# A depthwise convolution of four taps, moved from VectorE into the input projection as accumulating matmuls

## The chip, the cores and the metric

The kernel runs on one core of a Trainium2 chip. The metric is the device time of one execution in microseconds. Engines are named as in the profile: PE is TensorE's matmul (PEld its weight load), DVE is VectorE, ACT is ScalarE, POOL is GpSimd, SP is SyncE, which here only issues DMAs.

## What is computed

The input x is 8 batches of 1024 tokens of 128 features, all in float32. Two blocks follow each other. The first is a state-space block, and the change lies in its head:

```python
x = layernorm(x)
xz = x @ W_in.T                         # 128 -> 512
xi, z = split(xz)                       # 256 each
xc = depthwise_conv(xi, conv_w)         # 4 taps back in time, per channel, zeros before token 0
u  = silu(xc + conv_b)
bc = u @ W_x.T; Bm, Cm = split(bc)      # 16 states each
delta = softplus(u @ W_dt.T + b_dt)
h[t] = exp(delta[t] * A) * h[t-1] + u[t] * delta[t] * Bm[t];  y[t] = h[t] . Cm[t]
x1 = x + ((y + u * D) * silu(z)) @ W_out.T
```

The second is a mixture of experts on layernorm(x1): one shared expert, and the best 3 of 15 routed experts for each token, weighted by the softmax of the router.

## The kernel before

The program is in two parts. The **first part** goes over the 8 batches, one batch per step, software-pipelined: in one step stand the head of batch n = b + 1 ("front"), the scan and gating of batch b ("back"), and the output projection, second layernorm, router and dispatch of batch m = b - 1 ("route"). A prologue does the front of batch 0, steps 0 to 8 follow; steps 2, 3 and 4, 5 are a hardware loop of two iterations. The dispatch writes each token's row to the slots of its experts in DRAM: for each batch, 24 indirect DMAs issued by GpSimd (`dispatch`, L493), which need the slot numbers that DVE counts (`slots`, `PU`, L932). The **second part** goes over 208 tiles of 128 rows of the sorted tokens, one expert's weights each, and then adds up each token's results. It starts when the last dispatch has landed.

Nothing schedules the program at run time but semaphores: each engine runs its own list of instructions in the order in which its `step` function writes them. Two banks of PSUM, WD[0] and WD[1] (1024 columns each), are shared by all large results. `SLOT` says which bank a result uses and `release` which semaphore frees it: xnt, xi0, z0, ua, x2t, lg in bank 0, and out, xi1, z1, ub, lv, y0, y1 in bank 1.

The head of a batch, with XN the normalised x:
- PE `p1` (L1110) transposes XN to channels by tokens, ACT `front` (L558) copies it to XT in SBUF.
- PE `inner` (L1119) multiplies with W_in, in four groups of 128 output channels, xi0, xi1, z0 and z1; a group is two matmuls of 512 columns. In float32 the profile shows each matmul as two records.
- ACT `taps` (L565) writes the current token's tap and the bias to CA; DVE `conv` (L764) adds the three earlier taps, each one pass over 1023, 1022 or 1021 tokens with the projection read from PSUM. ACT `silus` (L578) makes U of CA, and (L582) ZS of z.
- PE `p2` (L1129) multiplies U with W_dt and W_x and (L1136) transposes U. DVE `tok_a`, `tok_b` and `facs` compute delta and the factors of the scan, PE `p3` (L1145) and ACT `expo` stand between them.

In a step these pieces are interleaved with the others. PE: `p1`, xi0, output projection of m (`outp`, L1231), xi1, the ranks for the slots (L1222), the state sums of b (`states`, L1158), z0, z1, `p2`, then the scan of b (`levels`, `ys`). ACT: `front`, `taps`, `hb` (L571, the copy of the state sums to HB), `silus`, and the rest. DVE: conv of xi0, residual and second layernorm statistics of m (`x1`, L867, `ln2`), conv of xi1, `slots`, `ln2_apply`, `tok_a`, layernorm statistics of the batch after next, `merge`, `tok_b`, `ln_apply` (XN, L755), `facs`, then gating and splits; the last are the gating of b, L816 and L823, for which the output projection in the next step waits. GpSimd: RS for `ln2`, eight dispatches of the batch before, RS for `ln`, the sums ACC (L479, L481), 16 dispatches, then the masks DG and QM.

Of the kernel before, what the change touches and what calls it, by code (L numbers as in the profile page):

```python
# [127 lines left out]
def build(nc, d, out):  # L128
    ctx, first, second = ExitStack(), ExitStack(), ExitStack()
    with ctx:  # L130
# [8 lines left out]
        def sem(name):  # L139
# [9 lines left out]
        XN = sb("XN", [P, C, P]); XT = sb("XT", [P, L]); CA = sb("CA", [P, EH, L])  # L149
# [10 lines left out]
        w_in = sb("w_in", [P, 2 * E]); conv_w = sb("conv_w", [P, EH, 4]); conv_b = sb("conv_b", [P, EH])  # L160
# [70 lines left out]
        (a_k, a_xt, a_c0, a_z, a_u, a_hb, a_ut, a_sp, a_ln, a_ke, a_e, a_h, a_m) = [  # L231
            sem("act_" + s) for s in "const xt c0 z u hb ut sp ln ke e hi mid".split()]
        (v_k, v_ln, v_ve, v_conv, v_ab, v_g, v_m0, v_w, v_x, v_r, v_l, v_m, v_gate, v_x1, v_c) = [
            sem("dve_" + s) for s in "const ln var conv ab g m0 w x rest lo merge gate x1 chain".split()]
# [315 lines left out]
        def _(a):  # L550
# [3 lines left out]
            def front(n):  # L554

                a.wait_ge(p_xnt, n.at(1, 1))
                wait(a, p_z, n.at(2, 0))
                a.activation(XT[:], WD[SLOT["xnt"]][:], ACT.Copy).then_inc(a_xt, 1)  # L558

            def taps(n):  # L560

                for h in range(EH):
                    a.wait_ge(p_xi, n.at(2, h + 1))
                    wait(a, a_u, n.at(2, 0))
                    a.activation(CA[:, h], WD[SLOT[f"xi{h}"]][:], ACT.Identity, scale=conv_w[:, h, 3:4], bias=conv_b[:, h:h + 1]).then_inc(a_c0, 1)  # L565
# [7 lines left out]
            def silus(n):  # L573

                for h in range(EH):
                    a.wait_ge(v_conv, n.at(2, h + 1))
                    wait(a, p_out, n.at(1, -1))
                    a.activation(U[n.par][:, h], CA[:, h], ACT.Silu).then_inc(a_u, 1)  # L578
# [59 lines left out]
            def prologue(b):  # L638
                front(b); taps(b); silus(b); soft(b); ut(b); expo(b); split(b); middle(b)
# [16 lines left out]
            def step(b):  # L656
# [8 lines left out]
                if front_:  # L665
                    taps(n)
# [55 lines left out]
        def _(v):  # L722
# [687 lines left out]
```

## Time and profile before

| | |
|---|---|
| timed runs | 1001.33 us median of 3 (999.98 to 1002.79) |
| span of the profiled execution | 1002.3 us (its own time is not given apart from the span) |
| PE busy | 719.4 us, 72%, 4976 records |
| DVE busy | 640.9 us, 64% |
| ACT busy | 419.4 us, 42% |
| POOL busy | 590.1 us, 59% |
| L1119, the input projection | 72.9 us in 128 records, 706 ns each |
| L764, the three earlier taps | 61.3 us in 48 operations, 1281 ns each |
| L493, dispatch | 202.4 us in 192, idle before them 59.7 |
| mean granted clock of PE | 0.886 |

"Granted clock" is the share of full speed that PE was allowed: 1.0 is 2.4 GHz and 0.5 is 1.2 GHz, and there are only these two levels; a value between is a mean over a stretch. Busy time of an instruction group is what its instructions took, not what they cost the program. The chain that ended last is by its lines 18% L493, 9% and 5% GpSimd's work in the second part, 26% "issue" (time in which an engine waited for nothing that the profile shows), and 2% each L764 and L1119.

### The profile page before, as it was taken

The page shows a single profiled execution, that of the slowest core. Times are in us where ns is not written, and L with a number is a line of the kernel's source. Part 1 is how long each engine was busy: PE and PEld are TensorE (multiplying, and loading weights), DVE is VectorE, ACT ScalarE, POOL GpSimd, SP SyncE. Part 2 cuts the span into 40 slices and gives each one's busy share as a digit, 9 for nine tenths or more (in the row PEclk, how much of TensorE's full clock was granted, in tenths as well). Part 3 has the DMA queues.
Part 4 walks back from the last instruction along what each step waited for, and adds up shares of the span by engine and source line. Part 5 has one row for each costly group of instructions (what it writes and reads, how often), then busy time and mean ns, then how long its engine had stood idle before and what let it go on. Part 6 is the DMA issues. An engine that isn't in the chain of part 4 may idle for free.

```text
span 1002.3 us, 20863 instructions
## 1 busy us (share of the span) xinstructions
PE 719.4 (72%) x4976; PEld 581.9 (58%) x4976; DVE 640.9 (64%) x2027; ACT 419.4 (42%) x1109; POOL 590.1 (59%) x694
## 2 busy tenths in 40 slices
PE   2664766787877668686636866877777877778992
PEld 1443546565565555556625556776767767666771
DVE  2654876788877888967544723555555555552788
ACT  1542152342523315251103424666666666665440
POOL 0100322077682846756667774888888888887221
PEclk9877886788987889897768887999999999999996
DMA  6064460927466292655941322333333233335996
GB/s 160 0 99 68 84 125 17 150 75 130 90 157 102 79 146 75 147 88 145 288 163 43 117 66 73 96 85 90 91 86 88 84 92 89 89 99 152 308 301 183
DMA packets 141750, 115.79 MB, mean 116 GB/s; under 512 B 16350, under 2 KB 131683, under 8 KB 141570
## 3 DMA queue, kind: packets, MB, share of 16 engines
q1 hardware_dynamic: 128898, 89.88, 39.7%
q0 software_dynamic: 12800, 25.30, 8.3%
q8 instruction: 22, 0.36, 0.2%
q14 instruction: 30, 0.25, 0.1%
HBM read 66.96 MB, written 49.20 MB: 116 GB/s over the span
## 4 chain that ended last, share of the span: by engine, by line
POOL 38%; issue 26%; DVE 11%; PE 8%; DMA 8%; SPq 4%; POOLq 2%; ACT 2%; DVEq 0%; ACTq 0%
POOL dslot L493 18%; POOL dy L534 9%; POOL gtp L533 5%; DMA XL<-in_x_dram 3%; DVE OQ L1077 3%; DMA out_dram<-OQ 2%; DVE CA L764 2%; PE WD L1119 2%; POOL ACC L481 1%; POOL ACC L479 1%; PE PM L1333 1%; PE WD L1145 1%; SPq L288 1%; SPq L419 1%; DMA dq<-PTQ 1%
## 5 line engine op out<-in xcount | busy, mean ns | idle before, releaser
L493 POOL DMA_INDIRECT dslot<-XW,PU x192 | 202.4, 1054 | 59.7 <-issue 59.7
L534 POOL DMA_INDIRECT dy<-YT,ID x208 | 210.6, 1012 | 36.3 <-POOL gtp L533 28.0
L1046 DVE COPY WS<-WE 128x642 f32 x208 | 115.1, 553 | 117.6 <-issue 93.8
L1333 PE MATMUL PM<-WS,HT 128*128 128x128 f32 x832 | 127.4, 276 | 0.0
L1333 PEld LDWEIGHTS PM<-WS,HT 128*128 128x128 f32 x832 | 110.0, 193 | 0.2
L695 ACT ACTIVATE XTT<-WD 128x128 f32<-128x128 f32 x208 | 57.7, 278 | 119.6 <-PE WD L1317 109.4
L1119 PE MATMUL WD<-XT,w_in 128*128 128x512 f32 x128 | 72.9, 706 | 41.9 <-DVE X L867 17.8
L1052 DVE TENSOR_TENSOR YT<-PM,WS 128x128 f32<-128x128 f32 x208 | 59.1, 284 | 45.4 <-PE PM L1333 43.4
L1325 PE MATMUL WD<-XTT,WS 128*128 128x128 f32 x416 | 68.4, 288 | 26.6 <-ACT XTT L695 25.2
L1194 PE MATMUL WD<-MT,UT 128*128 128x128 f32 x256 | 63.5, 338 | 32.0 <-issue 21.9
L764 DVE SCALAR_TENSOR_TENSOR CA<-WD,conv_w,CA 128x1023 f32<-128x1023 f32 (+2 forms) x48 | 61.3, 1281 | 34.5 <-ACT CA L565 27.0
L1325 PEld LDWEIGHTS WD<-XTT,WS 128*128 128x128 f32 x416 | 55.1, 193 | 38.1 <-ACT XTT L695 34.3
L1194 PEld LDWEIGHTS WD<-MT,UT 128*128 128x128 f32 x256 | 51.1, 248 | 35.2 <-issue 26.9
L1119 PEld LDWEIGHTS WD<-XT,w_in 128*128 128x128 f32 x128 | 25.7, 215 | 72.8 <-issue 21.7
L1317 PE MATMUL WD<-ident,XS 128*128 128x128 f32 x208 | 57.6, 277 | 13.9 <-DMA XS<-dslot 13.9
L702 ACT ACTIVATE HT<-WD,WS 128x128 f32<-128x128 f32 x208 | 64.7, 365 | 5.6 <-issue 5.0
L1247 PEld LDWEIGHTS PA<-SW,HS 128*128 128x128 f32 x512 | 59.4, 192 | 10.2 <-issue 8.1
L533 POOL TENSOR_TENSOR gtp<-mh 1x1 f32<-1x1 f32 x208 | 55.6, 267 | 13.7 <-DVE YT L1052 11.0
L1247 PE MATMUL PA<-SW,HS 128*128 128x128 f32 x512 | 60.0, 275 | 2.8 <-ACT YSH L654 1.6
L1195 PE MATMUL WD<-QM,HB 128*128 128x128 f32 x256 | 60.7, 327 | 0.0
L453 POOL TENSOR_TENSOR RS<-VE,mhalf 128x8 f32<-128x8 f32 x8 | 13.4, 1675 | 80.3 <-DVE VE L748 80.2
L1325 PE MATMUL PA<-XTT,WS 128*128 128x128 f32 x208 | 36.2, 297 | 34.2 <-ACT HT L702 16.2
(163 smaller groups left out, 1568.1 us busy)
## 6 DMA issues: line engine op xcount, KB each, us to landing
XS<-dslot SPq DMA_DIRECT2D x208, 64.5 KB, 1.9
YQ<-dy SPq DMA_DIRECT2D x48, 256.0 KB, 4.6
XK<-dk SPq DMA_DIRECT2D x48, 224.0 KB, 9.2
dk<-PT SPq DMA_DIRECT2D x8, 672.0 KB, 3.3
XQ<-dq SPq DMA_DIRECT2D x48, 112.0 KB, 9.8
WE<-in_we_dram SPq DMA_DIRECT2D x1, 4815.0 KB
XL<-in_x_dram SPq DMA_DIRECT2D x8, 512.0 KB, 15.0
XR<-in_x_dram SPq DMA_DIRECT2D x8, 512.0 KB, 16.1
```

The lines of the kernel that those rows point to most:

```text
L493: g.indirect_dma_start(dslot.ap(), bass.IndirectOffsetOnAxis(ap=PU[:, k, t:t + 1], axis=0), XW[:, k, t, :], None).then_inc(d_sc, 16)
L533: g.tensor_tensor(gtp[:, 2:3], mh1[:], mh1[:], ALU.add).then_inc(g_s, 1)
L534: g.indirect_dma_start(dy.ap(), bass.IndirectOffsetOnAxis(ap=ID[j.c % UN][:, 0:1], axis=0), YT[j.c % UN][:], None, bounds_check=TOPK * TOK ...
L702: x = a.activation(HT[j.c % 4][:, h], h_slot(j, h), ACT.Gelu, bias=WS[j.c % UN][:, F + h:F + h + 1])
L764: x = v.scalar_tensor_tensor(CA[:, h, j:], ps[:, 0:L - j], conv_w[:, h, k:k + 1], CA[:, h, j:], ALU.mult, ALU.add)
L1046: v.tensor_copy(WS[j.c % UN][:], WE[:, e]).then_inc(v_ws, 1)
L1119: x = t.matmul(ps[:, k * 512:(k + 1) * 512], w_in[:, m * P:(m + 1) * P], XT[:, k * 512:(k + 1) * 512], start=True, stop=True)
L1194: t.matmul(o, UT[b.par][:, c, h * P:(h + 1) * P], MT[k][:, cc], start=True, stop=False)
L1195: x = t.matmul(o, HB[:, h * P:(h + 1) * P], QM[b.par][:, c], start=False, stop=True)
L1247: x = t.matmul(PA[:, c], HS[q.c % 2][:, f, c * P:(c + 1) * P], SW2[:, f], start=(f == 0), stop=(f == FS // P - 1))
L1325: x = t.matmul(h_slot(j, h), WS[j.c % UN][:, h * P:(h + 1) * P], XTT[j.c % 4][:], start=True, stop=True)
L1333: x = t.matmul(o_slot(j), HT[j.c % 4][:, h], WS[j.c % UN][:, F + FH + P + h * P:F + FH + P + (h + 1) * P], start=(h == 0), stop=(h == FH - 1))
```

## The change

The convolution is linear and per channel, so tap k of it can be applied to the weights: the projection of the tokens shifted by 3 - k with W_in scaled by that tap. The kernel now makes WC, four copies of the xi half of W_in, each scaled with one tap (one DVE multiply in `constants`; conv_w comes as a constant of 128 x 4 x 256 values, 512 KB, where it had 4 KB). XT gets three zero columns in front. The groups xi0 and xi1 become, for each half of 512 columns, four matmuls that accumulate in PSUM, over XT shifted by 0 to 3 columns. `taps` and `conv` and the tile CA are gone; ACT's silu reads the PSUM bank with the bias. The banks of xi0 and xi1 are freed by the silus. PE's first wait on the DVE constants is for all eight of them.

```diff
-        XN = sb("XN", [P, C, P]); XT = sb("XT", [P, L]); CA = sb("CA", [P, EH, L])
+        XN = sb("XN", [P, C, P]); XT = sb("XT", [P, 3 + L]); WC = sb("WC", [P, 4, E])
...
-                a.activation(XT[:], WD[SLOT["xnt"]][:], ACT.Copy).then_inc(a_xt, 1)
-
-            def taps(n):
-
-                for h in range(EH):
-                    a.wait_ge(p_xi, n.at(2, h + 1))
-                    wait(a, a_u, n.at(2, 0))
-                    a.activation(CA[:, h], WD[SLOT[f"xi{h}"]][:], ACT.Identity, scale=conv_w[:, h, 3:4], bias=conv_b[:, h:h + 1]).then_inc(a_c0, 1)
+                a.activation(XT[:, 3:], WD[SLOT["xnt"]][:], ACT.Copy).then_inc(a_xt, 1)
...
                 for h in range(EH):
-                    a.wait_ge(v_conv, n.at(2, h + 1))
+                    a.wait_ge(p_xi, n.at(2, h + 1))
                     wait(a, p_out, n.at(1, -1))
-                    a.activation(U[n.par][:, h], CA[:, h], ACT.Silu).then_inc(a_u, 1)
+                    a.activation(U[n.par][:, h], WD[SLOT[f"xi{h}"]][:], ACT.Silu, bias=conv_b[:, h:h + 1]).then_inc(a_u, 1)
...
                 if front_:
                     front(n)
-                if front_:
-                    taps(n)
                 if back:
                     hb(b)
...
-            def conv(n, h):
-
-                ps = WD[SLOT[f"xi{h}"]]
-                v.wait_ge(a_c0, n.at(2, h + 1))
-                for k in (2, 1, 0):
-                    j = 3 - k
-                    x = v.scalar_tensor_tensor(CA[:, h, j:], ps[:, 0:L - j], conv_w[:, h, k:k + 1], CA[:, h, j:], ALU.mult, ALU.add)
-                    if k:
-                        link(x)
-                x.then_inc(v_conv, 1)
...
-                v.wait_ge(v_k, 6)
+                v.memset(XT[:, 0:3], 0.0).then_inc(v_k, 1)
+                v.tensor_tensor(WC[:], w_in[:, 0:E].unsqueeze(1).broadcast_to([P, 4, E]), conv_w[:], ALU.mult).then_inc(v_k, 1)
+                v.wait_ge(v_k, 8)
...
-                if front:
-                    conv(n, 0)
                 if route:
                     x1(m, SLOT["out"])
                     ln2(m)
-                if front:
-                    conv(n, 1)
...
-            t.wait_ge(v_k, 3)
-
-
-            release = {"xnt": (a_xt, 1, 1), "xi0": (v_conv, 2, 1), "xi1": (v_conv, 2, 2), "z0": (a_z, 2, 1), "z1": (a_z, 2, 2),
+            t.wait_ge(v_k, 8)
+
+
+            release = {"xnt": (a_xt, 1, 1), "xi0": (a_u, 2, 1), "xi1": (a_u, 2, 2), "z0": (a_z, 2, 1), "z1": (a_z, 2, 2),
...
                     for k in range(2):
-                        x = t.matmul(ps[:, k * 512:(k + 1) * 512], w_in[:, m * P:(m + 1) * P], XT[:, k * 512:(k + 1) * 512], start=True, stop=True)
+                        if m < 2:
+                            for tap in range(4):
+                                x = t.matmul(ps[:, k * 512:(k + 1) * 512], WC[:, tap, m * P:(m + 1) * P], XT[:, k * 512 + tap:k * 512 + tap + 512], start=(tap == 0), stop=(tap == 3))
+                        else:
+                            x = t.matmul(ps[:, k * 512:(k + 1) * 512], w_in[:, m * P:(m + 1) * P], XT[:, 3 + k * 512:3 + (k + 1) * 512], start=True, stop=True)
                     x.then_inc(p_xi if m < 2 else p_z, 1)
```

PE's list in step 1, from the transposes of XN to those of U, before:

```order
L1110 MATMUL WD0<-ident,XN 128x128 x8
L1119 MATMUL WD0<-XT,w_in 128x512 x2
L1231 MATMUL WD1<-w_out,U0 128x128 x16
L1119 MATMUL WD1<-XT,w_in 128x512 x2
L1158 MATMUL SM<-UT1,W 128x256 x7
L1119 MATMUL WD0<-XT,w_in 128x512 x2
L1119 MATMUL WD1<-XT,w_in 128x512 x2
L1129 MATMUL SM<-w_bcd,U0 128x48 x16
```

and of the change, where L1099 is xi and L1101 is z:

```order
L1088 MATMUL WD0<-ident,XN 128x128 x8
L1099 MATMUL WD0<-XT,WC 128x512 x8
L1213 MATMUL WD1<-w_out,U0 128x128 x16
L1099 MATMUL WD1<-XT,WC 128x512 x8
L1140 MATMUL SM<-UT1,W 128x256 x7
L1101 MATMUL WD0<-XT,w_in 128x512 x2
L1101 MATMUL WD1<-XT,w_in 128x512 x2
L1111 MATMUL SM<-w_bcd,U0 128x48 x16
```

No group has moved, but xi0 and xi1 have eight matmuls where they had two.

ACT's list in step 1, from the copy to XT on, before:

```order
L558 ACTIVATE XT<-WD 128x1024
L565 ACTIVATE CA<-WD,conv_b,conv_w 128x1024 x2
L571 ACTIVATE HB<-SM 128x256
L578 ACT_TABLE_LOAD
L578 ACTIVATE U<-CA 128x1024 x2
L582 ACTIVATE ZS<-WD 128x1024 x2
```

and of the change, where L564 is HB, L571 the silu of xi and L575 that of z:

```order
L558 ACTIVATE XT<-WD 128x1024
L564 ACTIVATE HB<-SM 128x256
L571 ACT_TABLE_LOAD
L571 ACTIVATE U<-WD,conv_b 128x1024 x2
L575 ACTIVATE ZS<-WD 128x1024 x2
```

The taps stood between XT and HB; now nothing does.

## Rows read from the trace of the kernel before

**Rows 1.** waits of DVE from 470 to 606 us, then the timeline at three places

```profile
DVE BT L931 <- DMA dslot<-XW,PU: 16.7, 3, 10.2
...
486.36 0.18 DVE L932 CAST PU<-PF 128x24 uint32<-128x24 f32 x1 [0.23 <-issue]
...
486.61 0.24 POOL L490 TENSOR_TENSOR gtp<-mh 1x1 f32<-1x1 f32 x1 [2.34 <-DVE PU L932]
...
604.64 2.56 SPq L401 DMA_DIRECT2D XS<-dslot  x3
```

**Rows 2.** windows, operations on CA alone: length, DVE, ACT, clock, DMA share, GB/s

```profile
112.20:131.00 18.80, 7.69 (x6) 4.42 (x4) 0.91 0.95 149
...
179.10:200.30 21.20, 7.69 (x6) 4.41 (x4) 0.82 1.08 144
...
238.30:257.60 19.30, 7.69 (x6) 4.41 (x4) 0.91 1.08 138
...
293.80:319.50 25.70, 7.69 (x6) 4.41 (x4) 0.80 0.90 130
...
357.30:380.20 22.90, 7.68 (x6) 4.41 (x4) 0.93 1.03 142
...
417.60:435.20 17.60, 7.69 (x6) 4.41 (x4) 1.00 1.06 131
```

**Rows 3.** timeline of step 3: start, length, engine, line, operation, count, [idle before]

```profile
238.33 1.96 PE L1119 MATMUL WD<-XT,w_in 128*128 128x512 f32 x4 [1.21 <-ACT XT L558]
...
239.38 1.22 DVE L823 TENSOR_TENSOR U<-U,ZS 128x1024 f32<-128x1024 f32 x1
...
240.76 3.81 PE L1231 MATMUL WD<-w_out,U 128*128 128x128 f32 x32 [0.47 <-DVE U L823]
...
241.56 3.92 DVE L764 SCALAR_TENSOR_TENSOR CA<-WD,conv_w,CA 128x1023 f32<-128x1023 f32 x3 [0.95 <-ACT CA L565]
...
245.40 1.21 DVE L867 TENSOR_TENSOR X<-WD,XR 128x1024 f32<-128x1024 f32 x1
...
249.73 4.06 PE L1158 MATMUL SM<-UT,W 128*128 128x256 f32 x14
...
253.63 3.60 PE L1119 MATMUL WD<-XT,w_in 128*128 128x512 f32 x8
...
253.83 0.38 ACT L571 ACTIVATE HB<-SM 128x256 f32<-128x256 f32 x1 [3.50 <-PE SM L1158]
...
255.53 2.00 ACT L578 ACTIVATE U<-CA 128x1024 f32<-128x1024 f32 x2
...
257.58 3.77 PE L1129 MATMUL SM<-w_bcd,U 128*128 128x48 f32 x32 [0.35 <-ACT U L578]
```

**Rows 4.** timeline, two groups of PE at other places

```profile
307.62 3.78 PE L1119 MATMUL WD<-XT,w_in 128*128 128x512 f32 x4 [7.58 <-DVE X L867]
...
428.24 3.19 PE L1158 MATMUL SM<-UT,W 128*128 128x256 f32 x14
```

**Rows 5.** a window, two pieces of the chain of waits, two rows of DVE's timeline

```profile
10.00:12.00 2.00, 0.00 (x0) 0.00 (x0) 0.00 (x0) 0.00 (x0) 0.00 (x0) 1.00 0.32 53
...
19.25 3.73 PE WD L1119 x4
...
35.83 3.88 PE SM L1129 x32
...
83.62 1.64 DVE L741 BATCH_NORM_STATS2 ST<-XL 128x6 f32<-128x128 f32 x8 [8.54 <-DMA XL<-in_x_dram]
...
137.27 1.64 DVE L741 BATCH_NORM_STATS2 ST<-XL 128x6 f32<-128x128 f32 x8 [1.73 <-DMA XL<-in_x_dram]
```

**Rows 6.** timeline of DVE in the prologue, step 1 and step 3

```profile
13.82 2.14 DVE L755 TENSOR_SCALAR XN<-XL,MV,RS 128x128 f32<-128x128 f32 x8
...
143.84 2.38 DVE L803 TENSOR_TENSOR GG<-DEL,aneg 128x128 f32<-128x128 f32 x1
...
270.12 6.17 DVE L755 TENSOR_SCALAR XN<-XL,MV,RS 128x128 f32<-128x128 f32 x8 [0.78 <-POOL RS L453]
```

More of the change, by code:

```diff
@@ L159, in build @@
         msk = sb("msk", [P, 4, CG, HALF]); rowmask = sb("rowmask", [P, C])
-        w_in = sb("w_in", [P, 2 * E]); conv_w = sb("conv_w", [P, EH, 4]); conv_b = sb("conv_b", [P, EH])
+        w_in = sb("w_in", [P, 2 * E]); conv_w = sb("conv_w", [P, 4, E]); conv_b = sb("conv_b", [P, EH])
         w_bcd = sb("w_bcd", [P, EH, 3 * N]); bdt = sb("bdt", [P, N]); alog = sb("alog", [P, N]); aneg = sb("aneg", [P, N])
@@ L230, in build @@
             sem("pe_" + s) for s in "xnt xi z bcd ut dec lv hb a m y out".split()]
[L231 to L234, printed above, removed]
+        (a_k, a_xt, a_z, a_u, a_hb, a_ut, a_sp, a_ln, a_ke, a_e, a_h, a_m) = [
+            sem("act_" + s) for s in "const xt z u hb ut sp ln ke e hi mid".split()]
+        (v_k, v_ln, v_ve, v_ab, v_g, v_m0, v_w, v_x, v_r, v_l, v_m, v_gate, v_x1, v_c) = [
+            sem("dve_" + s) for s in "const ln var ab g m0 w x rest lo merge gate x1 chain".split()]
         g_rs, g_dg, g_qm, g_c = [sem("pool_" + s) for s in "rstd diag qm masks".split()]
@@ L638, in prologue @@
             def prologue(b):
-                front(b); taps(b); silus(b); soft(b); ut(b); expo(b); split(b); middle(b)
+                front(b); silus(b); soft(b); ut(b); expo(b); split(b); middle(b)
             def shared(q):
@@ L945, in constants @@
                 v.tensor_copy(BT[:, 0], ereg[:]).then_inc(v_k, 1)
-                v.wait_ge(v_k, 6)
+                v.memset(XT[:, 0:3], 0.0).then_inc(v_k, 1)
+                v.tensor_tensor(WC[:], w_in[:, 0:E].unsqueeze(1).broadcast_to([P, 4, E]), conv_w[:], ALU.mult).then_inc(v_k, 1)
+                v.wait_ge(v_k, 8)
             def prologue(z):
-                ln(z); constants(); ln_apply(z); conv(z, 0); conv(z, 1); ln(z.next()); tok_a(z); ln_apply(z.next()); tok_b(z); facs(z); split_middle(z); split_low(z)
-            NL = {"front": 4 + 1 + 2 + 6 + 1, "back": 8 + 3, "route": 8 + C + 3, "ln": 2}
+                ln(z); constants(); ln_apply(z); ln(z.next()); tok_a(z); ln_apply(z.next()); tok_b(z); facs(z); split_middle(z); split_low(z)
+            NL = {"front": 1 + 2 + 6 + 1, "back": 8 + 3, "route": 8 + C + 3, "ln": 2}
             def step(b):
@@ L1385 @@
         "rowmask": (idx[:, None] // 16 == np.arange(8)[None, :]).astype(f32),
-        "w_in": g["W_in"].T, "conv_w": two(g["conv_w"].reshape(256, 4)), "conv_b": two(g["conv_b"])[:, :, 0],
+        "w_in": g["W_in"].T, "conv_w": np.broadcast_to(g["conv_w"].reshape(256, 4).T, (128, 4, 256)), "conv_b": two(g["conv_b"])[:, :, 0],
         "w_bcd": two(w_bcd), "bdt": np.broadcast_to(g["b_dt"], (128, 16)), "alog": np.broadcast_to(g["A_log"], (128, 16)),
```

## The prediction

> **What bounds the kernel now.** I read first how the two parts of the program meet, then one batch in order of time, then the same stretch of all batches, and last the start.
>
> The expert part loads its first tiles at 604.64 us [rows 1] and cannot start before GpSimd's last dispatch has landed. The change touches nothing behind that point, so the question is how far that instant moves. Ahead of it stands a chain on GpSimd: the slot numbers of batch 5 (PU) are ready at 486.36, GpSimd had been idle for 2.34 us until they came [rows 1], and from there the slot numbers of each next batch wait until the dispatch before has landed (DVE's BT waited three times for it, 16.7 us [rows 1]). So the 118 us from 486.4 to 604.6 are a fixed tail, and whatever delays the steps before it delays the end by as much.
>
> In the steps no engine is full: over the whole program the busiest, PE, has 72% and DVE 64% (the table above). A step is a chain across engines with two halves. The first, which the change rewrites, goes from the end of the copy to XT to the first matmul of L1129. The second goes through DVE's long list to the next XT; it took 36 to 38 us (from 257.6 to 293.8, from 319.5 to 357.3, from 380.2 to 417.6) and nothing in it is edited. The windows of rows 2 are the first halves of steps 1 to 6: 18.8, 21.2, 19.3, 25.7, 22.9 and 17.6 us, together 125.5 us [rows 2]. The operations that read or write CA hold DVE for 7.7 and ACT for 4.4 us in each [rows 2]; about 2.0 of ACT's is the silu, which stays.
>
> How step 3 passes through it [rows 3]: XT is done at 238.3. xi0, two matmuls in four records, takes 1.96 us. PE then waits for the gating (239.38 + 1.22) and does the output projection, 3.81 us, while ACT and DVE do the convolution of xi0, 3.92 us. DVE adds the residual (L867, 1.21 us), which frees bank WD1 for xi1. Behind that come the states, 4.06 us, HB at 253.83, the silus from 255.53, 2.00 us for both, and L1129 at 257.58. Two things matter. The first convolution was hidden: DVE ended it at 245.5, PE the output projection at 244.6. And the four z matmuls, 3.60 us, ran from 253.63 on, beside ACT and DVE [rows 3].
>
> **What the change does to that half.** Removed per batch: two ACT taps and six DVE operations. Added: 12 matmuls of 512 columns. Four matmuls are eight records in 3.60 us and two are four in 1.96 us [rows 3], so the tail of a group is 0.32 us and eight matmuls take 2 x 3.60 - 0.32 = 6.9 us at the 2.4 GHz level. At the 1.2 GHz level two took 3.78 us [rows 4], so eight take 14 to 15.
>
> Two orders change. PE goes in order, so xi0's eight matmuls stand ahead of the output projection, and xi1's eight ahead of ranks, states and z. ACT goes in order too: with the taps gone, HB, which waits for the states, is the first thing behind XT, ahead of the silu of xi0. And the banks of xi0 and xi1 are now freed by the silus and not by the convolution, so z moves from beside the silus to behind the first of them. Counted from XT's end:
> - xi0 is done at 7.0; the gating, done at 2.3, no longer matters; output projection 3.8, so 10.8; residual 1.2 and a hand-over of 0.1, so 12.1.
> - xi1 6.9: 19.0. DVE has nothing of this half to do meanwhile.
> - ranks 0.7 (by the gap ahead of the states, an estimate); states 3.19 [rows 4] to 4.06 [rows 3]: 22.9 to 23.8.
> - HB, table load and the first silu end 2.8 us behind the states (253.79 to 256.6 in step 3 [rows 3]): 25.7 to 26.6.
> - z, four matmuls, 3.6, and then L1129: 29.3 to 30.3. I take 30.
>
> Six steps: 6 x 30 = 180, less 125.5, is **+54.5 us**. The long steps of before (25.7 and 22.9) had a stall of DVE in front of the residual, which xi0 and the output projection now fill; they lose 4 and 7 us, the short ones 11 to 12.
>
> The start: WC is one 1024-wide DVE multiply ahead of ln_apply, priced like the 1024-wide multiply L823, 1.22 us [rows 3]. conv_w becomes a transfer of 512 KB; from 10 to 12 us, with the constants still being issued, the DMA engines were busy for a share of 0.32 [rows 5], so it is nearly free: bounds 0 and 2 us, I take 0.3. Batch 0's xi and z went from 19.25 to 35.83, at first at the slow level, 3.73 us for two matmuls [rows 5]. Now there are 32 xi records, some four of them slow (3.6) and the rest fast (12.1), and z 3.6: 19.3 against 16.6, +2.7. Together +4.2. In step 0, without an output projection, the first half grows by about 10 us, but DVE was idle there for 8.54 us until the x of batch 2 landed [rows 5]; counted with the levels, which stand behind L1129 on PE, 2.1 are left over. In step 1 the wait for x of 1.73 us [rows 5] goes, since L1129 comes later. Start, step 0 and step 1: 4.2 + 2.1 - 1.7 = **+4.6**.
>
> Clock: step 2's half was granted 0.82 [rows 2], and began after a rest of PE; xi0 would have four to five more slow records there: **+2**. Bounds: 0, and the rival below.
>
> GpSimd beside DVE: the slot numbers now come about 6 us ahead of L1129 and no longer with it, so the first eight dispatches are over when RS is wanted, and ACC moves from beside XN to beside the end of merge and tok_b. Beside ACC, XN took 6.17 us against 2.14 in the prologue [rows 6]; one operation of tok_b took 2.38 us beside ACC in step 1 [rows 6]. What is won at XN is lost ahead of it, where it delays L1145 and ACT's exponentials, for which facs waits. Four steps, each between -3 and +2; by the nearest row, that of step 1, +0.5 each: **+2**.
> The Trainium skill (GPSIMD Engine Reference, 8. Key points) says that GpSimd shares its SBUF interfaces with VectorE and contends with DVE instructions in a two-port mode or with two SBUF inputs. The XN row agrees. By that rule merge's first operation, which reads PSUM, would pass beside ACC unharmed; if ACC fell on merge alone, this term would be about -10 and the time 1053.
>
> Sum: 54.5 + 4.6 + 2 + 2 = 63. The profiled execution spans 1002.3 us; no time outside the span is given for it, and the timed runs, 999.98 to 1002.79 with a median of 1001.33, leave no room for any. 1002.3 + 63 = **1065 us**, 6% slower; counted from the median it is 1064.
>
> **Rivals.**
> *The convolution on DVE was what held the step: faster.* Place: the head of each step, on DVE. For it: 7.7 us of DVE's work per batch go, and the second convolution with its tap lay on the path. If the added matmuls lay beside other work, a step would give back 3.9 of convolution and 1.2 of tap: 6 x 5 = 30 us, time 972. It decides for this where a group of eight costs less than some 4.5 us (the 2.0 of now and half of the 5). Against: no row shows a record under 0.41 us, and nothing may pass the groups on PE. 4%.
> *Partly absorbed.* The second half shrinks by 3 us a step, because ACC lies better, and the added work keeps PE at 2.4 GHz in what follows, another 2: 1065 - 30 = 1035. Against: DVE's list starts with an operation that waits for L1129, so its earlier freedom is worth nothing. 13%.
> The Trainium skill (TensorE: Matmul & The Clock Gate, What's actually happening) says that the clock is throttled by default and that activity of the array releases it. The rows agree (0.82 in step 2, 1.00 in step 6 [rows 2]). By it the added matmuls run fast and speak for this case rather than for the next.
> *The added matmuls run at 1.2 GHz.* Then each pair costs 3.78 - 1.96 = 1.8 us more, the 16 matmuls of a batch 14.6; with half of them slow in six steps and all in the prologue 44 + 10: about 1119. For it: the pairs of 3.78 and 3.73 us [rows 4, 5]. Against: these stood behind a rest of PE, the new ones follow each other. 8%.
> *No change*, by whatever cancels: 2%. That GpSimd bounds the longer step has no chance of its own: it was idle ahead of PU [rows 1], and its work does not grow.
>
> **Numbers.** The forecast has 73% and a range of its own of 1048 to 1085; partly absorbed 13%, slow clock 8%, faster 4%, the same 2%. To leave out two in ten, the lower end goes to the middle of the absorbed case, 1035, and the upper to 1092. A change within 0.3% (3 us) cannot be told from none here. Faster 0.04, the same 0.02, slower 0.94.
>
> **What would show it.** Right: about 30 us from XT's end to the first w_bcd matmul in steps 1 to 6; 6.9 us for each group of eight; HB ahead of the first silu and z behind it; DVE idle some 8 us ahead of the residual; slot numbers of batch 5 at about 549; the tail of 118 us and the expert part behind it as before. Wrong: a first half under 25 us, a second under 34 or over 40, groups of 14 us, or a shorter tail.

## Result and the profile after

The change makes the kernel 11% slower: 1115.19 us median of 4 runs (1110.46 to 1118.16), beside 1000.65 us for the kernel before on the same chip, a ratio of 1.1139 [1.109, 1.1188]. The profiled execution spans 1114.8 us, 112.5 more than that of before. The forecast was 1065. Medians and ranges are of all executions of a kernel; the ratios leave out slow ones, more than 1.5% above the fastest of the same kernel (such as 1094.48 with the masks late, 1018.86 with ACC moved in the kernel before, 993.08 and 996.94 of the last version).

The page after, cut to the rows that the reading needs:

```profile
PE 822.3 (74%) x5168; PEld 628.3 (56%) x5168; DVE 589.3 (53%) x1981; ACT 401.9 (36%) x1093; POOL 587.4 (53%) x694
...
PE 36%; POOL 20%; issue 18%; DVE 15%; ACT 4%; DMA 3%; SPq 3%; POOLq 1%; DVEq 1%; ACTq 0%
...
L1099 PE MATMUL WD<-XT,WC 128*128 128x512 f32 x256 | 132.1, 676 | 25.0 <-ACT XT L558 16.4
```

PE has 103 us more of work, DVE 52 and ACT 17.5 less, and no engine is full. By this page alone one could call it PE's 103 us. It is not so simple: the chain that ended last now goes through PE for 36% of the span (8% before), but part of the 112 us comes, as shown below, from where DVE's and GpSimd's work now stands.

Where the time went, by stages. First half is from the end of the copy to XT to the first matmul with w_bcd, second from there to the next XT (the last one to the output projection of step 7):

| us | before | after | difference | forecast |
|---|---|---|---|---|
| start, up to XT of step 1 | 112.1 | 122.9 | +10.8 | +6.3 |
| six first halves | 126.2 | 197.2 | +70.9 | +56.5 |
| six second halves | 234.9 | 264.1 | +29.2 | +0.3 |
| slot numbers of batch 5 at | 486.4 | 597.7 | +111.3 | +63 |
| from there to the expert part | 118.2 | 119.0 | +0.8 | 0 |
| expert part | 397.8 | 398.1 | +0.3 | 0 |

(Forecast puts the clock's 2 us with the first halves, and in the second halves the wait for x of 1.7 us that goes and GpSimd's 2 that come.)

The windows of the six first halves answer to [rows 2], with all instructions counted (the ends are rounded, so that a window can be some 0.2 us short of its half in the table); columns: length, busy time and count of PE, PEld, DVE, ACT, POOL, granted clock, DMA share, GB/s:

```profile
122.90:151.40 28.50, 24.13 (x86) 13.87 (x87) 8.55 (x33) 4.81 (x6) 1.64 (x1) 1.00 0.93 146
194.90:228.90 34.00, 29.30 (x90) 16.03 (x91) 10.53 (x45) 4.85 (x6) 6.98 (x7) 0.86 0.69 97
274.20:307.70 33.50, 28.99 (x90) 15.89 (x91) 10.57 (x45) 4.81 (x5) 7.46 (x8) 0.87 0.72 100
352.50:386.20 33.70, 29.08 (x90) 15.91 (x91) 10.46 (x45) 4.81 (x5) 7.16 (x8) 0.87 0.70 100
431.50:464.80 33.30, 28.78 (x90) 15.88 (x91) 10.57 (x45) 4.81 (x6) 7.40 (x8) 0.87 0.73 99
509.50:542.90 33.40, 29.04 (x90) 15.92 (x91) 10.65 (x45) 4.81 (x6) 7.49 (x8) 0.87 0.68 88
```

Step 1 runs wholly at 2.4 GHz and takes 28.7 us, to the first matmul at 151.65. The others have a clock of 0.86 or 0.87 and take five more. The timeline of step 3 after shows which five, and where the 8.5 are by which its second half grew. It answers to [rows 3]; columns: start, length, engine, line, operation, count, [idle before]. XT ends at 274.19:

```profile
274.34 9.64 PE L1099 MATMUL WD<-XT,WC 128*128 128x512 f32 x16 [1.21 <-ACT XT L558]
...
283.82 3.73 PE L1213 MATMUL WD<-w_out,U 128*128 128x128 f32 x32
...
287.75 1.23 DVE L847 TENSOR_TENSOR X<-WD,XR 128x1024 f32<-128x1024 f32 x1 [12.00 <-PE WD L1213]
...
289.02 7.14 PE L1099 MATMUL WD<-XT,WC 128*128 128x512 f32 x16 [1.48 <-DVE X L847]
...
296.44 3.19 PE L1140 MATMUL SM<-UT,W 128*128 128x256 f32 x14
...
299.67 0.38 ACT L564 ACTIVATE HB<-SM 128x256 f32<-128x256 f32 x1 [25.48 <-PE SM L1140]
...
301.37 2.12 ACT L571 ACTIVATE U<-WD,conv_b 128x1024 f32<-128x1024 f32 x2
...
302.53 5.40 PE L1101 MATMUL WD<-XT,w_in 128*128 128x512 f32 x8 [2.90 <-ACT U L571]
...
307.77 3.67 PE L1111 MATMUL SM<-w_bcd,U 128*128 128x48 f32 x32
...
316.35 2.16 POOL L479 TENSOR_TENSOR ACC<-X,XW 128x1024 f32<-128x1024 f32 x1
...
318.59 2.34 POOL L481 TENSOR_TENSOR ACC<-ACC,sb 128x1024 f32<-128x1024 f32 x1
...
318.70 2.38 DVE L783 TENSOR_TENSOR GG<-DEL,aneg 128x128 f32<-128x128 f32 x1
...
321.53 3.78 PE L1127 MATMUL WD<-tlv,GG 128*128 128x512 f32 x4 [5.28 <-DVE CT L785]
...
322.12 2.13 DVE L746 TENSOR_SCALAR XN<-XL,MV,RS 128x128 f32<-128x128 f32 x8
...
341.17 5.43 DVE L839 COPY PTQ<-PT 128x192 bf16<-128x192 bf16 x7
...
341.99 2.04 POOL L464 TENSOR_TENSOR DG<-ident,M 128x512 f32<-128x512 f32 x2
...
343.99 1.89 POOL L471 TENSOR_TENSOR QM<-QF,rowmask 128x1024 f32<-128x1024 f32 x1
...
349.39 1.96 PE L1088 MATMUL WD<-ident,XN 128*128 128x128 f32 x8 [4.48 <-DVE DT L889]
```

And the same operations in the second half of step 3 before:

```profile
268.00 0.29 DVE L803 TENSOR_TENSOR GG<-DEL,aneg 128x128 f32<-128x128 f32 x1
...
270.07 2.16 POOL L479 TENSOR_TENSOR ACC<-X,XW 128x1024 f32<-128x1024 f32 x1
...
272.31 2.35 POOL L481 TENSOR_TENSOR ACC<-ACC,sb 128x1024 f32<-128x1024 f32 x1
...
287.68 1.05 DVE L859 COPY PTQ<-PT 128x192 bf16<-128x192 bf16 x7
...
291.52 1.09 PE L1110 MATMUL WD<-ident,XN 128*128 128x128 f32 x8 [0.94 <-DVE DT L909]
```

Three things are to be seen in the second half. ACC now lies beside GG, which takes 2.38 us for 0.29, where it lay beside XN. GpSimd's masks DG and QM now lie beside DVE's seven copies to PTQ, which take 5.43 us for 1.05. And PE, which had rested 4.48 us, does the transposes of XN at the 1.2 GHz level, 1.96 us for 1.09. In the first half, xi0 begins at that level too (9.64 us; in step 1 it took 7.11), and z, behind a rest of 2.90 us, takes 5.40 for 3.60.

### The profile page after: what moved, and what is told of

The parts are those of the page before. It is cut to its first block, busy times and chain, and to the rows that moved or that the text cites. A ratio compares the mean times of both kernels' runs of the same rounds, so it can differ in the third digit from the quotient of the medians.

```text
span 1114.8 us, 21149 instructions
## 1 busy us (share of the span) xinstructions
PE 822.3 (74%) x5168; PEld 628.3 (56%) x5168; DVE 589.3 (53%) x1981; ACT 401.9 (36%) x1093; POOL 587.4 (53%) x694
## 4 chain that ended last, share of the span: by engine, by line
PE 36%; POOL 20%; issue 18%; DVE 15%; ACT 4%; DMA 3%; SPq 3%; POOLq 1%; DVEq 1%; ACTq 0%
PE WD L1099 12%; POOL dy L534 8%; POOL dslot L493 7%; POOL gtp L533 5%; PE WD L1101 4%; PE WD L1127 3%; PE WD L1213 3%; PE SM L1111 3%; DVE PTQ L839 2%; DVE OQ L1055 2%; PE SM L1140 2%; PE WD L1176 2%; DMA out_dram<-OQ 1%; PE WD L1177 1%; PE WD L1088 1%
## 5 line engine op out<-in xcount | busy, mean ns | idle before, releaser
L493 POOL DMA_INDIRECT dslot<-XW,PU x192 | 198.8, 1035 | 60.1 <-issue 60.1
L534 POOL DMA_INDIRECT dy<-YT,ID x208 | 210.7, 1013 | 36.6 <-POOL gtp L533 27.6
L1024 DVE COPY WS<-WE 128x642 f32 x208 | 114.2, 549 | 122.9 <-issue 94.8
L1099 PE MATMUL WD<-XT,WC 128*128 128x512 f32 x256 | 132.1, 676 | 25.0 <-ACT XT L558 16.4
L1099 PEld LDWEIGHTS WD<-XT,WC 128*128 128x128 f32 x256 | 54.3, 218 | 95.2 <-issue 66.4
L1307 PE MATMUL WD<-XTT,WS 128*128 128x128 f32 x416 | 69.3, 290 | 24.2 <-ACT XTT L686 23.4
L1176 PE MATMUL WD<-MT,UT 128*128 128x128 f32 x256 | 64.2, 342 | 31.1 <-issue 21.0
L564 ACT ACTIVATE HB<-SM 128x256 f32<-128x256 f32 x8 | 3.1, 383 | 184.6 <-PE SM L1140 184.6
L1299 PE MATMUL WD<-ident,XS 128*128 128x128 f32 x208 | 57.6, 277 | 13.4 <-DMA XS<-dslot 13.4
L773 DVE TENSOR_TENSOR D<-SM,bdt 128x128 f32<-128x128 f32 x8 | 2.3, 292 | 113.7 <-PE SM L1111 113.7
## 6 DMA issues: line engine op xcount, KB each, us to landing
WE<-in_we_dram SPq DMA_DIRECT2D x1, 4815.0 KB, 22.9
```

The lines of the kernel that those rows point to most:

```text
L493: g.indirect_dma_start(dslot.ap(), bass.IndirectOffsetOnAxis(ap=PU[:, k, t:t + 1], axis=0), XW[:, k, t, :], None).then_inc(d_sc, 16)
L534: g.indirect_dma_start(dy.ap(), bass.IndirectOffsetOnAxis(ap=ID[j.c % UN][:, 0:1], axis=0), YT[j.c % UN][:], None, bounds_check=TOPK * TOK ...
L1024: v.tensor_copy(WS[j.c % UN][:], WE[:, e]).then_inc(v_ws, 1)
L1099: x = t.matmul(ps[:, k * 512:(k + 1) * 512], WC[:, tap, m * P:(m + 1) * P], XT[:, k * 512 + tap:k * 512 + tap + 512], start=(tap == 0), st ...
L1176: t.matmul(o, UT[b.par][:, c, h * P:(h + 1) * P], MT[k][:, cc], start=True, stop=False)
L1307: x = t.matmul(h_slot(j, h), WS[j.c % UN][:, h * P:(h + 1) * P], XTT[j.c % 4][:], start=True, stop=True)
```

## The experiments

Four things were open: what the matmuls alone cost, and what is due to the place of ACC and of the masks, to the order on ACT, and to the clock. Ratios are to the kernel before, run beside each. A gain in us is the difference of two medians; the kernel before had medians of 1000.65 to 1005.02 beside the different runs, so such a difference is known to some 4 us. The rows of a step are named as above; first and second halves are in us, for steps 1 to 6.

**ACC between the second and third dispatch group.** GpSimd's list in a step, in the changed kernel:

```diff
+                if late:
+                    dispatch(b.next(-2), (1,))
                 if route:
                     acc(b.next(-1))
                 if late:
-                    dispatch(b.next(-2), (1, 2))
+                    dispatch(b.next(-2), (2,))
```

> The changed kernel (1115 us, first expert tile load near 717), with GpSimd's sums ACC moved from ahead of the 16 last dispatches to between the eight of the second and the eight of the third choice. Theory P (port contention on the path): in the changed kernel ACC stands beside tok_b in steps 2 to 5, GG takes 2.38 us instead of 0.29 and L1127 starts 14.2 us behind the first w_bcd matmul instead of 11.1, and PE carries that through to the second merge (DVE waits for PA 1.46 us). With ACC 10 us later, beside gating and facs, L1127 comes at 11.1 again and the second half of steps 2 to 5 shrinks by 3 to 4 us each: 12 to 16 us less, about 1101. Rival C (the clock of PE alone made the second half long): no change, 1112 to 1118.

Measured: 1085.96 us (1084.60 to 1087.75), ratio 1.0829 [1.0739, 1.0918]; 29 us of the 114 go, more than either theory gave (12 to 16, and none). The timeline of its step 3 shows why:

```profile
302.02 0.29 DVE L785 TENSOR_TENSOR GG<-DEL,aneg 128x128 f32<-128x128 f32 x1
...
303.36 2.13 DVE L748 TENSOR_SCALAR XN<-XL,MV,RS 128x128 f32<-128x128 f32 x8
...
310.40 2.18 POOL L479 TENSOR_TENSOR ACC<-X,XW 128x1024 f32<-128x1024 f32 x1
...
321.39 1.05 DVE L841 COPY PTQ<-PT 128x192 bf16<-128x192 bf16 x7
...
326.01 2.04 POOL L464 TENSOR_TENSOR DG<-ident,M 128x512 f32<-128x512 f32 x2
```

The copies to PTQ now begin 29.8 us behind the first w_bcd matmul (321.39 less 291.63) and no longer 33.4, the masks as before 34.4, so that they slipped behind PTQ as well, and in steps 2 to 4 both collisions went at once. The second halves were 43.3, 36.6, 35.8, 36.7, 41.5, 42.8, against 43.3, 45.2, 44.7, 45.2, 44.6, 41.1 after: 8.5 to 9 us less in steps 2 to 4. In step 5 the masks met the router instead: DVE's DT, 0.29 us elsewhere, took 4.08 us beside them. The price, not foreseen, stands in the waits of DVE in step 4 (waited for, us in all, times, longest):

```profile
DVE X L849 <- issue: 13.1, 1, 13.1
```

The residual waited 13.1 us for nothing that the profile shows, and that first half took 39.5.

**The masks wait until the router's logits are read**, in the changed kernel:

```diff
+                if front and route:
+                    g.wait_ge(v_lg, b.next(-1).at(1, 1))
                 if front:
                     diag(b.next())
```

> The changed kernel, with GpSimd waiting for the router's DT (v_lg) before it makes the masks DG and QM, so that they stand beside the gating and the next xi0 and no longer beside the copies to PTQ. Theory P: the seven PTQ copies take 1.05 us in all again instead of 5.43 in steps 2 to 5, and since the router and the next XT stand behind them, those steps lose 4.4 us each: 17 us less, about 1098. The gating beside the masks gets longer, by up to 4 us, hidden behind xi0's matmuls, which end 9 us behind XT. Rival: the lengthened gating ends behind xi0 and gives half of it back: about 1106. Rival C (clock only): no change.

Measured: 1087.99 us (1076.62 to 1094.48), ratio 1.079 [1.0658, 1.0921]; 27 us go, where 17 were expected. The timeline at the end of step 2 reads

```profile
260.67 1.05 DVE L841 COPY PTQ<-PT 128x192 bf16<-128x192 bf16 x7
...
264.50 1.09 PE L1090 MATMUL WD<-ident,XN 128*128 128x128 f32 x8 [1.52 <-DVE DT L891]
...
266.80 7.11 PE L1101 MATMUL WD<-XT,WC 128*128 128x512 f32 x16 [1.21 <-ACT XT L560]
```

so with the masks away from PTQ the copies take 1.05 us, PE rests 1.52 us and not 4.5, and transposes and xi0 are fast. ACC still lies beside tok_b, and the second halves keep that part (39.1, 42.8, 39.5, 39.8, 42.3, 41.4). Steps 2 and 5 are some 3 us longer than 3 and 4: DVE waits 4.0 us there for PE's first levels and not 1.0, and in step 2 PE does them at a granted clock of 0.53, in step 3 at 1.00. Here too step 4 had a long first half, 36.2, with 11.3 us in which DVE waited for nothing that the profile shows.

**The silus of xi ahead of HB** on ACT, in the changed kernel:

```diff
                     front(n)
+                    silus_u(n)
                 if back:
                     hb(b)
                 if front_:
-                    silus(n)
+                    silus_z(n)
```

> The changed kernel, with ACT's two silus of xi ahead of HB instead of behind it, so that they run while PE does xi1, ranks and states; z then follows the states at once. Theory O (the order on ACT puts HB, a table load and a silu, 2.8 us, between states and z, and PE's rest there lets its clock fall): the first half of steps 1 to 6 goes from 33 to 28 us: 3 us for the order and 1.2 to 1.7 for z at 2.4 GHz; six steps and a bit in step 0: 27 us less, about 1088. Rival (PE's work alone is the bound of the half, the silus are covered by anything): under 6 us less.

Measured: 1083.22 us (1076.52 to 1084.62), ratio 1.0778 [1.0683, 1.0873]. First halves 25.6, 27.6, 28.3, 28.9, 28.8, 27.6. Bank WD[0] is free before the states are done, z follows them without a rest and is fast (timeline of PE in step 3):

```profile
282.31 3.19 PE L1143 MATMUL SM<-UT,W 128*128 128x256 f32 x14
...
285.34 3.60 PE L1104 MATMUL WD<-XT,w_in 128*128 128x512 f32 x8
```

So 32 us of the 114 are HB's place ahead of the silus, z's slow clock included. That place itself is not new: HB stood ahead of the silus in the kernel before as well. But there the banks were freed by the convolution, and z ran beside the silus; since the silus themselves free the banks, z waits for HB too.

**One tap of four.** The matmuls of the three earlier taps are left out:

```diff
-                            for tap in range(4):
+                            for tap in (3,):
```

> The changed kernel with only the current token's tap: two matmuls per group instead of eight; the three earlier taps are left out, so the output differs. It takes away the 12 added matmuls of a batch and keeps all else: no taps on ACT, no convolution on DVE, HB ahead of the silus, GpSimd's dispatch early. Theory M (the matmuls are the price and the rest of the change is a gain): 16 to 20 us a step less for six steps, time 985 or below, under the kernel before. Theory M+O (matmuls about 12 us a step on the path, slow clock included, and the order on ACT and the contention with GpSimd cost the rest): the first half is 20 us, the second stays at 44 to 46 in steps 2 to 5; 13 us times six and 12 for the start: about 1025, over the kernel before.

Measured: 1036.95 us (1033.24 to 1043.99), ratio 1.0362 [1.0269, 1.0455]. Leaving out the 12 matmuls of a batch gives back 78 us; everything else in the change, with DVE and ACT relieved of the convolution and nothing given to PE, is still 3.6%, some 36 us, slower than the kernel before. The expectation for this case was 1025. Its second halves are those of after within 0.9 us (44.2, 45.2, 44.7, 45.2, 44.6, 41.4).

**Work for PE in its rest.** At the end of PE's step four matmuls of 512 columns, in the changed kernel. They wait only for `v_x`, which DVE gives when it has made QF, long before; the transposes behind them wait for the router's DT, which frees their bank:

```diff
                     ys(b, 1)
+                if front:
+                    t.wait_ge(v_x, n.at(1, 1))
+                    for _ in range(4):
+                        t.matmul(SM[:, 0:512], ident[:], tlv[:, 0:512], start=True, stop=True)
```

> The changed kernel with four matmuls of 512 columns more at the end of each step of PE, into a bank that nobody reads then; they fill the rest that PE has before it transposes the next XN (4.5 us in step 3) and change no result. Theory C (PE's rest there is why the transposes took 1.96 instead of 1.09 us and the first six or seven records of xi0 0.85 instead of 0.43 us in steps 2 to 6): with PE busy both run at 2.4 GHz, 3 to 3.5 us a step, 15 us less in all, about 1100 if the changed kernel stands at 1115. Rival: the filler itself delays the transposes by its own length and eats the gain: 1110 to 1120.

Measured: 1101.81 us (1100.63 to 1110.73), ratio 1.1025 [1.094, 1.111]. More work for PE makes the kernel 13 us faster. The intervals of this ratio and of the changed kernel's, [1.109, 1.1188], just overlap; but the traces agree, with batch 5's slot numbers at 583.5 and not 597.7. The timeline of PE from the end of step 2 into step 3:

```profile
268.06 3.60 PE L1281 MATMUL SM<-tlv,ident 128*128 128x512 f32 x8
...
273.13 1.09 PE L1088 MATMUL WD<-ident,XN 128*128 128x128 f32 x8 [1.48 <-DVE DT L889]
...
275.43 7.11 PE L1099 MATMUL WD<-XT,WC 128*128 128x512 f32 x16 [1.21 <-ACT XT L558]
...
301.09 5.40 PE L1101 MATMUL WD<-XT,w_in 128*128 128x512 f32 x8 [2.90 <-ACT U L571]
```

Transposes and xi0 are fast again; z, behind its own rest, is not. The first halves are 28.7, 29.5, 31.0, 31.2, 31.0, 30.9.

**All four edits together.**

> The changed kernel with four edits at once: ACC between the dispatches of the second and third choice, masks behind the router's DT, silus of xi ahead of HB, four filler matmuls ahead of the transposes. If the prices are separate: second halves 36 (8.6 less in four steps, from 45), first halves 28 (5.3 less in six) and 25 with the fast clock: 1115 - 34 - 32 - 15 = about 1035. If they overlap (the silus' order already keeps the clock up, the collisions go together): 1050. In either case not under the kernel before: the matmuls' own 78 us stay.

Measured: 1054.38 us (1047.41 to 1055.67), ratio 1.053 [1.047, 1.059]. The four gains, 29, 27, 32 and 13, would add up to 101; together they are 61, since the first two remove partly the same, and PE's rest with them. First halves 25.6, 26.2, 26.2, 32.9, 26.2, 26.0; in step 4 DVE again waited, 12.1 us.

The filler is no longer free here. The timeline at the end of step 2:

```profile
247.71 3.60 PE L1288 MATMUL SM<-tlv,ident 128*128 128x512 f32 x8
...
248.38 0.17 DVE L896 TENSOR_TENSOR DT<-MX 128x24 f32<-128x24 f32 x1
...
251.15 1.04 PE L1095 MATMUL WD<-ident,XN 128*128 128x128 f32 x8
```

The router's DT is ready at 248.55, less than 1 us after PE came to the filler, and the transposes then wait until 251.15 for the filler to end. At the ends of steps 1 to 5 this delay is 2.3 to 2.9 us, some 13 in all; the second halves are 38.5 to 39.0 in steps 2 to 5, where the move of ACC alone had 35.8 to 36.7 in steps 2 to 4. The same stands in the two later experiments with the four edits. The three other edits without the filler were not run.

**The same move of ACC in the kernel before**, the edit of the first experiment.

> The kernel before (convolution on DVE), with ACC moved as in the first experiment. XN takes 2.1 instead of 6.2 us then. Theory H (this collision was hidden: the second merge waits for PE's levels, which do not depend on XN, so what DVE wins at XN it waits at the merge): within 3 us of the kernel before. Theory of the prediction's working (XN's 4 us stood on the path): four steps by 2.4 us, 10 us less.

Measured: 1004.68 us (996.73 to 1018.86, 10 runs), ratio 1.0015 [0.9972, 1.0059]. XN took 2.14 us and no longer 6.17, and from w_bcd to the router's logits it was 31.4 to 32.9 us in steps 2 to 5, beside 31.1 to 32.9 before. No cost of the slow XN can be told; the 10 us less of the other theory are outside the interval.

**The first silu ahead of HB in the kernel before.**

```diff
                     taps(n)
+                    silus_u(n, (0,))
                 if back:
                     hb(b)
                 if front_:
-                    silus(n)
+                    silus_u(n, (1,))
+                    silus_z(n)
```

> The kernel before, with ACT's first silu ahead of HB, so that the table load and one silu are over when the second convolution ends. Theory O: the first half of each step ends with the second silu right behind the convolution, 2.2 us earlier in seven steps: 12 to 15 us less, a ratio of 0.985 to 0.988. Rival (HB comes later or PE is not ready, since the states end there too): under 5 us.

Measured: 997.05 us (993.35 to 1007.15, 10 runs), ratio 0.9963 [0.9915, 1.0011]: too close to tell, and less than expected. First halves 17.5, 19.3, 18.9, 23.8, 18.9, 17.5. I had not counted that z ends on PE at the same time as the silus on ACT [rows 3], so that w_bcd waits for either.

**The matmuls alone.** In the kernel before each matmul of xi is done four times; the convolution stays on DVE:

```diff
-                        x = t.matmul(ps[:, k * 512:(k + 1) * 512], w_in[:, m * P:(m + 1) * P], XT[:, k * 512:(k + 1) * 512], start=True, stop=True)
+                        for _ in range(4 if m < 2 else 1):
+                            x = t.matmul(ps[:, k * 512:(k + 1) * 512], w_in[:, m * P:(m + 1) * P], XT[:, k * 512:(k + 1) * 512], start=True, stop=True)
```

> The kernel before, with each matmul of xi0 and xi1 done four times over (the last one counts, the result is the same); taps and convolution stay on ACT and DVE. Theory M (the added matmuls alone cost about what leaving them out of the changed kernel gave back, 78 us): xi0's extra 5 us put off the output projection by 4.6 and the residual with it, xi1's extra 5 put off tap and second convolution; first halves of steps 1 to 6 go from 21 to 30 or 31 us, start and step 0 add 14 to 18: 1070 to 1080. GpSimd stays late in this one, so the second halves stay at 36 to 38 us. Rival (much of the 78 was an effect of the longer step on the rest, not of the matmuls): under 1050.

Measured: 1063.53 us (1060.84 to 1068.87), ratio 1.0603 [1.0521, 1.0684], a little under the 1070 to 1080 of theory M and well over its rival. First halves 29.2, 32.3, 31.1, 28.3, 28.0, 29.7, second 43.0, 38.9, 37.4, 37.7, 37.3, 38.8: the second halves together are 1.7 us shorter than before (step 1 by 5.0, the others 3.2 longer in sum). In step 2 of this kernel:

```profile
234.69 0.29 DVE L803 TENSOR_TENSOR GG<-DEL,aneg 128x128 f32<-128x128 f32 x1
...
238.09 6.15 DVE L755 TENSOR_SCALAR XN<-XL,MV,RS 128x128 f32<-128x128 f32 x8 [1.96 <-POOL RS L453]
...
256.71 1.05 DVE L859 COPY PTQ<-PT 128x192 bf16<-128x192 bf16 x7
```

ACC lies beside XN, and the masks beside the gating, whose delay xi0's matmuls cover. So the added matmuls cost 62 us and hardly touch the second half; to drop the convolution behind them, which takes work from DVE and ACT, costs another 52, of which the traces show 31 in the second halves, 19 in the first and 4 at the start.

**The four edits with one tap**, the earlier taps left out.

> The sixth experiment (four edits on the changed kernel) with one tap only: two matmuls per group, the three earlier taps left out, so the output differs. It gives what the rest of the change is worth once its side effects are mended, at no price for the taps. From 1054: five to 10 us a step on PE less in six steps and 15 at the start: first halves 17 to 18, second 37 to 39: 975 to 990, under the kernel before. If it stays over 1000, the change's other parts cost something still unnamed.

Measured: 999.11 us (994.93 to 1008.53, 10 runs), ratio 0.9988 [0.9938, 1.0037]. Missed: it is level with the kernel before. Most first halves are short (15.3, 16.5, 18.3, 28.1, 17.6, 17.3), but step 4's holds a stall of DVE of 13.0 us, and second halves of 38.9 to 40.3 in steps 2 to 5, 44.8 in step 1, and a tail of 122.9 us behind batch 5's slot numbers (118.2 before) take the rest. The filler has a large part in this: it holds up the transposes by 2.3 to 3.1 us at the ends of steps 1 to 5, 14 us in all. Without it this kernel would by an estimate be near 985, within what was expected, if PE's clock stayed up; that was not run.

**The four edits with steps 2 to 5 written out**, in place of the loop of two iterations.

```diff
-            with eng.Fori(0, (NB - 4) // 2) as i:
-                step(Batch(i, 2))
-                step(Batch(i, 3))
+            for b in range(2, NB - 2):
+                step(Batch(0, b))
```

> The sixth experiment (four edits on the changed kernel) with steps 2 to 5 written out instead of the hardware loop of two iterations. Theory L (the stall of DVE ahead of the residual of step 4, 12.1 us without a releaser in the sixth experiment where the neighbouring steps wait some 6, comes with the loop's jump back): the first half of step 4 goes from 32.9 to 26.2 us like its neighbours: 7 us less, about 1047. Rival (it is where DVE's code is fetched anew, loop or not): the stall stays in some step, 1052 to 1056.

Measured: 1041.51 us (1040.13 to 1043.01), ratio 1.0362 [1.0314, 1.0410]. The waits of DVE around step 4, of the four edits first, then of this kernel; columns: waited for, us in all, times, longest:

```profile
DVE X L854 <- issue: 12.1, 1, 12.1
```

```profile
DVE X L853 <- PE WD L1219: 7.3, 1, 7.3
```

The first half of step 4 is 26.0 us where it was 32.9, and no other step has the stall. So it came with the loop, whose jump back stands ahead of step 4. Of the 13 us between the medians the traces show 7, at batch 5's slot numbers (529.7 and 522.3). The kernel before has a stall of the same kind at the same place: its timeline has the first convolution of step 4 start at 302.52 after 6.43 us idle without a releaser, which is what its 25.7 us have over the 19.3 of step 3 [rows 2].

**A version that beats both kernels**: the kernel before, with the first silu ahead of HB and the loop written out.

> The kernel before with the silu order of the eighth experiment (ratio 0.996) and steps 2 to 5 written out. Theory L: DVE's 5.7 us without a releaser ahead of the convolution of step 4 go, the first half of step 4 falls from 23.8 to about 19: ratio 0.990 to 0.993, a version under both kernels. Rival: as before, ratio 0.995 to 1.000.

Measured: 986.37 us (978.07 to 996.94, 6 runs) beside 1005.02, ratio 0.9782 [0.9735, 0.983], a gain larger than expected; it is clear of noise, but whether it reaches 2% is not. The edit of the silu alone gave 0.9963 [0.9915, 1.0011], the loop alone was not run. The execution profiled was the slowest of the six, only 2 us shorter than that of the silu alone, so its trace doesn't show where the gain lies. Its step 4 took 23.4 us still, now for another reason, which the timeline at its head shows:

```profile
288.71 4.48 DVE L921 TENSOR_TENSOR GK<-DT,RC 128x24 f32<-128x24 f32 x1
...
289.25 2.04 POOL L463 TENSOR_TENSOR DG<-ident,M 128x512 f32<-128x512 f32 x2
...
291.24 1.89 POOL L470 TENSOR_TENSOR QM<-QF,rowmask 128x1024 f32<-128x1024 f32 x1
```

An operation on 128x24 elements, 0.20 us elsewhere, was held for as long as the two masks ran, and the gating stands behind it.

## Why the forecast was wrong

The direction, the order of events in the first half and the fixed end were right; three terms of the sum were mis-sized, GpSimd beside DVE (+2), PE's clock (+2) and the start (+6.3), and 1115 lies outside the range of 1035 to 1092.

**Right.** Counted from XT's end in step 3, forecast and then measured: xi0 done 7.0, 9.8; output projection 10.8, 13.4; residual 12.1, 14.8; xi1 19.0, 22.0; states 22.9 to 23.8, 25.4; first silu 25.7 to 26.6, 28.2; w_bcd 29.3 to 30.3, 33.6. Of the seven steps between these only the first, xi0, and the last, z, are off by more than 0.5 us. In step 1, at full clock, the whole came to 28.7. HB stands ahead of the silus and z behind the first, a group of eight at 2.4 GHz takes 7.1 us (forecast 6.9), and the end behind batch 5's slot numbers kept its 118 us and the expert part its 398.

**Wrong: the step on GpSimd beside DVE (+2) and "nothing in it is edited".** The second halves grew by 29.2 us: by 7.3 to 8.5 in each of steps 2 to 5, where the forecast had +0.5 each, by 3.2 in step 6, and less 4.7 in step 1 (the 36 to 38 us given for before leave out step 1, which took 48.0). In step 3 it is 8.5: 4.4 from PTQ, 0.9 from the transposes, and the rest, some 3, from ACC beside tok_b, as in the second experiment, where the masks were out of the way and steps 3 and 4 took 3.3 and 2.2 us more than before. The forecast saw ACC move and set its loss against the gain at XN. The kernel before with ACC moved shows no gain that can be told (1.0015): XN had been beside the chain. So the bound to take was the loss without any credit. And the masks were not looked at, though they follow from the same shift: the slot numbers now come 8 us ahead of w_bcd and no longer with it, so GpSimd's list stands earlier against DVE's. ACC begins 8.6 us behind the first w_bcd matmul (316.35 less 307.77), where it began 12.5 behind (270.07 less 257.58 [rows 3]), and the masks move up from behind the router to beside PTQ. The first experiment took out both collisions, and the second halves of steps 2 to 4 with them went back to 35.8 to 36.7.

The Trainium skill (GPSIMD Engine Reference, 8. Key points) names as the partners in that contention DVE instructions in a two-port mode or with two SBUF inputs. The traces agree for GG and GK, which have two inputs in SBUF and were held (2.38 us, and 4.48 in the last version). The bf16 copies to PTQ have one input, in SBUF, and were held too; whether they ran in a two-port mode no row shows. The predicated copies of merge read PM from PSUM, and took as long beside ACC as in the second merge, apart from it:

```profile
316.53 1.50 DVE L764 COPY_PREDICATED MT<-msk,PM 128x256 f32<-128x256 int32 x2
...
336.61 1.48 DVE L764 COPY_PREDICATED MT<-msk,PM 128x256 f32<-128x256 int32 x2
```

The forecast had used this rule on ACC alone, and not on DG and QM.

**Wrong: the clock (+2).** The first halves grew by 14 us more than forecast with it. xi0 lost 2.4 to 2.9 us in steps 2 to 6 and z 1.8, together some 22; that a step at full clock is 28.7 and not the 30 of the sum gives back 8. The forecast held against slow matmuls that "the new ones follow each other". They do, but they follow a rest that the change itself makes: 4.48 us ahead of the transposes, since DVE's router is late behind PTQ, and 2.90 us ahead of z, since HB waits for the states and the silu for HB. The third experiment took out the second rest and z went to 3.60 us; the fifth filled the first one and xi0 went to 7.11.
The Trainium skill (TensorE: Matmul & The Clock Gate, What's actually happening) has the throttled state as the default and activity as what lifts it. The runs agree on both sides: 1.96 and 9.64 us behind a rest, 1.09 and 7.11 where filler work stood in it. The forecast had read that rule as speaking for this change ("partly absorbed"). In these runs it did so only where the added work lay ahead of what would be slow.

**Wrong: the start (+6.3, measured +10.8).** Batch 0's XT comes 1.8 us later, its xi and z take 3.8 more (forecast 2.7), step 0's first half grows by 13.1 (forecast 10), and of this the second half, where DVE had waited for x, takes back 8.6.

**The rivals.** That DVE's convolution held the step, and its removal would make the kernel faster, came true in no run: with three taps left out altogether the kernel was still 3.6% slower than before, and with four repairs on top level with it. Worth nothing it was not: in that last kernel five of the six first halves were 0.4 to 5.4 us shorter than before, and its filler cost some 14 us. The added matmuls did not run at 1.2 GHz as a whole: in step 3 xi0 took 9.64, not 14. The rival's 1119 was near the time by luck. The loss has two parts, 62 us of matmuls (run alone on the kernel before) and 52 us of what freeing DVE and ACT did to the order in time. The split depends on the order of the two steps: taken out of the changed kernel, the same matmuls give back 78 us, and 36 remain.

**Open.** The stall at the jump back was 6.4 us before and 5.7 with the silu ahead, and 11.3 to 13.1 in four of the experiments on the changed kernel; in the changed kernel itself DVE waits 12.2 us for the output projection there and no stall is seen. What sets its length, no run tells apart. Nor is it known how much of the 2.2% of the last version the written-out loop gives by itself, or what the changed kernel would take with the repairs but without the filler.

## What to carry to other kernels

Work taken off an engine that is hardly on the chain buys little (DVE's convolution was 2% of it), and shifts every later piece of that engine against the engines that it shares memory with: before such an edit, lay the other engine's long operations over the new times, one by one, and credit only what is on the chain. On engines that go in order ask of each removed instruction what it released, and what stands ahead of the one that releases it now; here HB stood ahead of the two silus all along, and cost 32 us once they had to free the banks. A matmul engine that gets more work but a new rest ahead of it pays for part of that work at the lower clock. And a repair is to be looked at again when another one is added: the filler gained 13 us where PE rested, and held PE up where it no longer did.

## What the runs showed of the hardware

- GpSimd's elementwise operations of about 2 us held short DVE operations with inputs in SBUF for as long as they ran: GG went from 0.29 to 2.38 us, seven copies of 128x192 bf16 from 1.05 to 5.43, GK from 0.20 to 4.48 (beside two such operations). The trace before had shown it at XN, and at GG in step 1 [rows 6]. Predicated copies that read PSUM were not held (1.50 and 1.48 us).
- Four matmuls with no use, 3.60 us in PE's rest, made the kernel 13 us faster; with that rest gone they delayed PE by 2.3 to 3.1 us a step.
- At the loop's jump back DVE stood for 12 us without a releaser in the kernel with the four edits; written out, the stall is gone and the whole is 13 us faster (1054.4 to 1041.5), of which the stall is 7.
